# Windowed attention of the second layer as small products on parts of the array, and the chunk stage as one loop

## The edit

In the window stage each head's scores are a product of 16 (padded to 32) rows on one of six positions of the array. ScalarE makes two masked copies of the keys, with par as scale, in place of GpSimd's spreading. V is projected per window and per parity of heads. Probabilities are scaled in place, turned two heads at a time, and mixed in 12 products with 32 columns. The output product of a pair is made in the loop and shares a bank with mix. In the chunk stage the loop covers all blocks with semaphores counted up beforehand, and the KV copy stands ahead of the wait for the outer products. The row of ones is set in the scan stage. Weights are reordered on the host.

```diff
+            pe.wait_ge(primed, 1)
             apply_t(0, 0, False)
-            apply_t(1, 1, False)
-            outer(0, 0, False)
-            apply_p(0, 0, False)
-            with pe.Fori(0, I // 2 - 1) as u:
+            with pe.Fori(0, I // 2) as u:
                 for s in range(2):
-                    i = 2 * u + 1 + s
-                    apply_t(i + 1, s)
-                    outer(i, 1 - s)
-                    apply_p(i, 1 - s)
-                    turn_r(i - 1, s)
-            outer(I - 1, 1)
-            apply_p(I - 1, 1)
-            turn_r(I - 2, 0)
+                    i = 2 * u + s
+                    apply_t(i + 1, 1 - s)
+                    outer(i, s)
+                    apply_p(i, s)
+                    turn_r(i - 1, 1 - s)
             turn_r(I - 1, 1)
...
+                if i + 2 < I:
+                    copy_kv(i + 2)
+                elif i + 2 == I:
+                    a.copy(spare[:, 6:7], c.par[:, 0:1]).then_inc(kv_ready, 1)
                 a.wait_ge(mn_done, i + 1)
...
-                if i + 2 < I:
-                    copy_kv(i + 2)
...
+            g.memset(c.tT[HALF:HALF + 1, :, :], 1.0).then_inc(ones_row, 1)
+            g.wait_ge(ones_row, 1)
...
+        VRING, SRING, NJ = 4, 3, HH
         qs = c.sb("qs", [HALF, 2, 2, P], F32, scope)
-        ks = c.sb("ks", [HALF, 2, 2, P], F32, scope)
-        kbd = c.sb("kbd", [HALF, 2, 2, HH, P], F32, scope)
-        DIAG = HALF + HD
-        VRING = 4
-        vbd = c.sb("vbd", [P, VRING, 2, HH * DIAG], F32, scope)
-        sc = c.sb("sc", [P, 2, NH, WL], F32, scope)
-        pbd = c.sb("pbd", [P, 2, NH, 2 * WL], F32, scope)
-        mx = c.sb("wmx", [P, 2, NH], F32, scope)
-        sm = c.sb("wsm", [P, 2, NH], F32, scope)
-        PTs = c.sb("PTs", [P, NH, P], F32, scope)
+        ke = c.sb("ke", [HALF, 2, 2, 2, P], F32, scope)
+        vbd = c.sb("vbd", [P, VRING, 2, NJ, 2, HD], F32, scope)
+        sc = c.sb("sc", [P, SRING, NH, WL], F32, scope)
+        mx = c.sb("wmx", [P, SRING, NH], F32, scope)
+        sm = c.sb("wsm", [P, SRING, NH], F32, scope)
+        PTs = c.sb("PTs", [P, NJ, P], F32, scope)
...
                 ins.then_inc(qk_done, 1)
                 if w:
                     pe.wait_ge(v_taken, w)
-                for ci in range(2):
-                    ins = pe.matmul(c.ps[:, V, 0:D], c.tT[0:HALF, ci, tok], WT[0:HALF, 2, ci, :], start=(ci == 0), stop=(ci == 1))
+                for win in range(2):
+                    for ci in range(2):
+                        for e in range(2):
+                            ins = pe.matmul(c.ps[wn(e), V, win * HALF:(win + 1) * HALF],
+                                            c.tT[0:HALF, ci, w * P + win * WL:w * P + (win + 1) * WL],
+                                            WT[0:HALF, 2, ci, e * HALF:(e + 1) * HALF],
+                                            start=(ci == 0), stop=(ci == 1), skip_group_check=True)
                 ins.then_inc(v_done, 1)
 
             def scores(w):
                 r = w % 2
-                pe.wait_ge(kbd_ready, w + 1)
+                pe.wait_ge(qk_taken, w + 1)
                 if w:
                     pe.wait_ge(s_taken, w)
-                for win in range(2):
-                    for hf in range(2):
-                        ins = pe.matmul(c.ps[win * WL:(win + 1) * WL, S + hf, 0:HH * WL], qs[:, r, hf, win * WL:(win + 1) * WL],
-                                        kbd[:, r, hf, :, win * WL:(win + 1) * WL], start=True, stop=True)
+                for of in range(2):
+                    for gg in range(3):
+                        for win in range(2):
+                            ins = pe.matmul(c.ps[wn(win), S + gg, of * P:(of + 1) * P].rearrange("p (e k) -> p e k", e=2),
+                                            qs[sl(gg), r, of, wn(win)], ke[sl(gg), r, of, :, wn(win)], start=True, stop=True)
                 ins.then_inc(s_done, 1)
 
             def turn(w):
-                pe.wait_ge(p_ready, 2 * (w + 1))
+                pe.wait_ge(p_ready, w + 1)
                 if w:
                     pe.wait_ge(pt_ready, w)
-                for h in range(NH):
-                    ins = pe.transpose(c.ps[:, TP + h // 4, (h % 4) * P:(h % 4 + 1) * P], pbd[:, w % 2, h, :], c.ident[:, :])
+                for j in range(NJ):
+                    ins = pe.transpose(c.ps[:, TP + j // 4, (j % 4) * P:(j % 4 + 1) * P],
+                                       sc[:, w % SRING, 2 * j:2 * j + 2, :].rearrange("p e k -> p (e k)"), c.ident[:, :])
                 ins.then_inc(turned, 1)
 
             def mix(w):
                 pe.wait_ge(pt_ready, w + 1)
                 pe.wait_ge(v_taken, w + 1)
                 if w:
-                    pe.wait_ge(o_taken, w)
+                    pe.wait_ge(y_taken, w)
+                for of in range(2):
+                    for win in range(2):
+                        for gg in range(3):
+                            ins = pe.matmul(c.ps[sl(gg), O, of * P + win * WL:of * P + (win + 1) * WL],
+                                            vbd[:, w % VRING, win, gg * 2 + of, :, :].rearrange("p e d -> p (e d)"),
+                                            PTs[:, gg * 2 + of, wn(win)], start=True, stop=True)
+                ins.then_inc(o_done, 1)
+
+            def out_project(i):
+                pe.wait_ge(o_taken, i + 1)
                 for hf in range(2):
-                    for h in range(HH):
-                        ins = pe.matmul(c.ps[0:HALF, O, hf * P:(hf + 1) * P], vbd[:, w % VRING, hf, h * HALF:(h + 1) * HALF],
-                                        PTs[:, hf * HH + h, :], start=(h == 0), stop=(h == HH - 1))
-                ins.then_inc(o_done, 1)
-
-            pe.wait_ge(prep, 3)
+                    K = HALF + hf
+                    ins = pe.matmul(c.ps[:, O, Y_COL:Y_COL + D], oT[0:K, hf, i * P:(i + 1) * P],
+                                    WT[0:K, 3, hf, :], start=(hf == 0), stop=(hf == 1))
+                ins.then_inc(y_done, 1)
+
             pe.wait_ge(c.window_loaded, 16 * 5)
             project(0)
             project(1)
@@ -1402,56 +1422,25 @@
             project(2)
             scores(1)
             for w in range(NP):
-                turn(w)
                 if w + 3 < NP:
                     project(w + 3)
+                if w:
+                    out_project(w - 1)
+                turn(w)
                 if w + 2 < NP:
                     scores(w + 2)
                 mix(w)
-            pe.wait_ge(o_taken, NP)
-            for i in range(I):
-                if i >= 2:
-                    pe.wait_ge(y_taken, i - 1)
-                for hf in range(2):
-                    K = HALF + hf
-                    ins = pe.matmul(c.ps[:, O + i % 2, 0:D], oT[0:K, hf, i * P:(i + 1) * P],
-                                    WT[0:K, 3, hf, :], start=(hf == 0), stop=(hf == 1))
-                ins.then_inc(y_done, 1)
+            out_project(NP - 1)
 
         @block.gpsimd
         def _(g):
-            g.memset(vbd[:, :, :, :], 0.0).then_inc(prep, 1)
-            g.wait_ge(prep, 1)
-            g.memset(pbd[:, :, :, :], 0.0).then_inc(prep, 1)
-            g.wait_ge(prep, 2)
-            g.memset(oT[HALF:HALF + 1, :, :], 1.0).then_inc(prep, 1)
-
-            def keys(w):
-                r = w % 2
-                g.wait_ge(qk_taken, w + 1)
-                if w >= 2:
-                    g.wait_ge(s_done, w - 1)
-                    g.wait_ge(p_ready, 2 * (w - 1))
-                for hf in range(2):
-                    ins = g.tensor_tensor(kbd[:, r, hf, :, :], ks[:, r, hf, :].unsqueeze(1).to_broadcast([HALF, HH, P]),
-                                          c.hmask[:, :].unsqueeze(2).to_broadcast([HALF, HH, P]), ALU.mult)
-                ins.then_inc(kbd_ready, 1)
-
-            keys(0)
-            keys(1)
+            for r in range(VRING):
+                g.memset(vbd[:, r, :, :, :, :], 0.0).then_inc(prep, 1)
             for w in range(NP):
-                r = w % 2
+                r = w % SRING
                 g.wait_ge(summed, w + 1)
-                if w >= 2:
-                    g.wait_ge(turned, w - 1)
-                g.wait_ge(kbd_ready, min(w + 2, NP))
-                for win in range(2):
-                    rows = slice(win * WL, (win + 1) * WL)
-                    g.wait_ge(p_ready, 2 * w + win)
-                    g.tensor_tensor(pbd[rows, r, :, rows], sc[rows, r, :, :],
-                                    sm[rows, r, :].unsqueeze(2).to_broadcast([WL, NH, WL]), ALU.mult).then_inc(p_ready, 1)
-                if w + 2 < NP:
-                    keys(w + 2)
+                g.tensor_tensor(sc[:, r, :, :], sc[:, r, :, :],
+                                sm[:, r, :].unsqueeze(2).to_broadcast([P, NH, WL]), ALU.mult).then_inc(p_ready, 1)
...
-                    a.wait_ge(kbd_ready, w - 1)
                     a.wait_ge(s_done, w - 1)
                 src = c.ps[0:HALF, QK, :].rearrange("c (n f p) -> c n f p", n=2, f=2)
```

(143 more changed lines are left out.)

## The computation

```python
def step(S, inp):                       # L0, per chunk of 16 tokens, D = 16
    kk = jnp.einsum('bhid,bhjd->bhij', ki, ki)
    T = eye + jnp.where(strict, bi[..., :, None] * kk, 0.0)
    rhs = bi[..., None] * (vi - jnp.einsum('bhcd,bhde->bhce', ki, S))
    U = jax.scipy.linalg.solve_triangular(T, rhs, lower=True)
    O = jnp.einsum('bhcd,bhde->bhce', qi, S) + jnp.einsum('bhij,bhje->bhie', jnp.where(incl, qk, 0.0), U)
    S_new = S + jnp.einsum('bhcd,bhce->bhde', ki, U)
...
# L1: windows of 64 tokens, 12 heads of 16
q, k, v = (proj(Wq), proj(Wk), proj(Wv))
attn = jnp.einsum('bhwnld,bhwnmd->bhwnlm', q, k) / SCALE + rel_pos_bias[:, rel_coords]
p = jax.nn.softmax(attn, axis=-1)
o = jnp.einsum('bhwnlm,bhwnmd->bhwnld', p, v)
y = jnp.einsum('bchw,oc->bohw', o, Wo_w) + Wo_b[None, :, None, None]
```

## Baseline

| what | value |
| --- | --- |
| time, median of 3 runs | 840.25 us (834.67 to 840.32) |
| the profiled execution | 839.34 us, span 837.5 us |
| TensorE products busy | 631.5 us, 75% |
| TensorE weight loads busy | 559.9 us, 67% |
| VectorE, ScalarE, GpSimd busy | 330.7, 256.6, 289.6 us |
| granted TensorE clock, mean | 0.794 of full |
| L1393 mix, products | 45.8 us |
| L1436 keys, L1451 probabilities on GpSimd | 53.2, 47.0 us |

### Profiler output for the unedited kernel

One profiled execution on the slowest core, in us unless ns is written; L12 is line 12 of the kernel. 1 busy time (PEld: TensorE's weight loads), 2 busy tenths in 40 slices (PEclk: granted clock), 3 DMA queues, 4 the chain that ended last, 5 costly groups with the idle time before them and its releaser, 6 DMA issues. The chain is left out here.

```text
span 837.5 us, 27925 instructions
## 1 busy us (share of the span) xinstructions
PE 631.5 (75%) x12306; PEld 559.9 (67%) x12306; DVE 330.7 (39%) x863; ACT 256.6 (31%) x541; POOL 289.6 (35%) x306
## 2 busy tenths in 40 slices
PE   5968700567769697859998237999998757999992
PEld 3745600467759575849998236888877757999982
DVE  4444882234535245231111714656664441111112
ACT  4333410123335332302222213434431323444422
POOL 4335800001117600012332057687871202434420
PEclk9985955559985555559999558999999557999997
DMA  3000203000009820200111279000000201111115
GB/s 105 1 0 23 58 4 75 4 4 0 0 19 332 206 49 21 85 19 25 38 38 33 78 178 317 1 2 1 1 1 1 76 0 29 39 39 39 43 29 156
DMA packets 32170, 45.44 MB, mean 54 GB/s; under 512 B 4724, under 2 KB 25461, under 8 KB 32101
## 3 DMA queue, kind: packets, MB, share of 16 engines
q1 hardware_dynamic: 25044, 35.19, 14.0%
q0 software_dynamic: 4768, 7.87, 3.4%
q10 hardware_dynamic: 2288, 1.40, 0.7%
HBM read 30.46 MB, written 10.32 MB: 49 GB/s over the span
## 5 line engine op out<-in xcount | busy, mean ns | idle before, releaser
L1091 PE MATMUL ps<-xTb,w1sb 96*128 96x128 f32 (+1 forms) x552 | 67.1, 279 | 0.0
L541 PE MATMUL ps<-KV,Xp 32*32 32x32 f32 x1536 | 19.0, 207 | 62.1 <-DVE Xp L645 47.4
L1091 PEld LDWEIGHTS ps<-xTb,w1sb 96*128 96x128 f32 (+1 forms) x552 | 65.3, 195 | 0.0
L541 PEld LDWEIGHTS ps<-KV,Xp 32*32 32x32 f32 x1536 | 17.3, 119 | 65.8 <-issue 65.8
L1451 POOL TENSOR_TENSOR pbd<-sc,wsm 64x768 f32<-64x768 f32 x32 | 47.0, 1468 | 28.4 <-DVE wsm L1519 27.0
L1436 POOL TENSOR_TENSOR kbd<-ks,hmask 96x768 f32<-96x768 f32 x32 | 53.2, 1682 | 7.3 <-ACT ks L1472 5.0
L1393 PEld LDWEIGHTS ps<-PTs,vbd 128*96 128x96 f32 x384 | 42.3, 163 | 12.0 <-issue 7.8
L155 PE MATMUL ps<-ident,XN 128*96 128x128 f32 x96 | 27.5, 425 | 28.4 <-DVE XN L130 28.4
L1101 PE MATMUL ps<-W,hTb 128*128 x276 | 48.5, 326 | 0.0
L1393 PE MATMUL ps<-PTs,vbd 128*96 128x128 f32 x384 | 45.8, 276 | 3.2 <-DVE tT L1528 1.6
L1061 POOL DMA_INDIRECT y_b<-yob,invb x23 | 22.7, 987 | 73.5 <-DVE yob L1171 73.5
(11 more groups left out here) (279 smaller groups left out, 1449.0 us busy)
## 6 DMA issues: line engine op xcount, KB each, us to landing
W<-in_L_ffn_w SPq DMA_DIRECT2D x32, 576.0 KB, 17.5
A<-row SPq DMA_DIRECT2D x16, 102.0 KB
tT<-in_x SPq DMA_DIRECT2D x16, 96.0 KB, 3.7
b2b<-in_L_ffn_b SPq DMA_DIRECT2D x2, 768.0 KB, 17.7
y_a<-zeros SPq DMA_DIRECT2D x1, 1536.0 KB
xn_a<-XN SPq DMA_DIRECT2D x4, 384.0 KB, 2.5
XN<-y_a SPq DMA_DIRECT2D x4, 384.0 KB, 4.2
xn_b<-XN SPq DMA_DIRECT2D x4, 384.0 KB, 2.5
```

The source lines that it names most:

```text
L541: ins = pe.matmul(out[sl(r), h], Xp[sl(r), s, slot(h), :, :].rearrange("p e m -> p (e m)"), kv[sl(r), s, :, h, :], start=True, stop=True)
L1091: ins = pe.matmul(c.ps[:, self.H_BANK + 2 * s + f // 3, (f % 3) * P:(f % 3 + 1) * P], w1, self.xT[0:K, s, hf, :], start=(hf == 0), stop=(h ...
```

## A guess before measuring

TensorE was taken to set the window stage's pace before; after, a ring of waits gives 12 us periods. 840 + 27 (window stage) - 14 (chunk stage) - 5 (earlier clock) is about 848 us, range 820 to 876.

## On the chip

Run time went up by 4.6%.

The changed kernel takes 876.68 us (median of four runs, 871.05 to 879.37) against 837.99 us for the kernel before. The ratio is 1.0456, with a 95% interval of 1.0387 to 1.0525: slower by 4.6%.

A forecast was written before the change was run, and what follows sets the result against it.

The forecast's parts named there:

- The ring: Window stage: mix(w) waits for VectorE's add_y(w-1), so TensorE stands still 4.7 us after scores(w+2) in each period.
- TensorE's work per pair: Window stage: mix, projection, output products, turn and scores together estimated at 5.3 us per pair at full clock.
- The period: Window stage loop: 10.0 us at full clock, taken as 12 us because the pause costs clock; 13 periods.
- The opening: Window stage before the counted periods: the 13 periods were counted from scores(2) near 507 us.
- the tail: End of the window stage: 15 us after the 13 periods, ending the stage near 678 instead of 651.
- The strongest way to the other side: Window stage: clock stays full, period 9.7 us, stage ends 30 us earlier, about 818 us; faster by over 1% had 0.27.
- The chunk stage: Chunk stage gives back 14 us: 9 of 12.0 us KV-copy waits, 5 first-run code; up to 5 more if clock comes earlier.
- code run the first time: Some first-run code is removed by the change, counted as 5 us.
- The clears and the output pass: Window stage: waiting for GpSimd's clears (11 us) and most of the separate output pass (10 us) saved, inside the +27.

## Looking back

### Why the prediction had the direction and not the size

**The main cause of the measured 876.68 us is a ring of waits that the new order of VectorE closes, paid for twice: as a standstill of TensorE and by the clock that this standstill takes away.** In each pair VectorE waits for the scores of two pairs ahead, makes their softmax, then the sum of the next pair, and only then adds the output product of the pair before; mix waits for that add, and the next scores stand behind mix. TensorE idles 4.51 us in a pair, is granted 0.56 of its clock from 520 to 640 us, and the period is mostly 14.0 to 14.7 us against 7.95 before. With the add moved ahead of the softmax and nothing else changed, the kernel took 802.15 us and the period was 7.23 us. With the order kept and products that nobody reads put into the pause, it took 827.99 us at a period of 10.00 us and a clock of 1.00. The window stage took 219.5 us in the changed kernel, 169.6 with the pause filled and 141.4 with the add moved ahead: about 50 us go with the clock and another 28 with the ring.

**The ring (right).** The prediction read from the order of the statements that TensorE would stand still between scores and mix for four vector passes, a reciprocal and an add, 4.7 us. Measured: 4.51 us. The Trainium skill bears on why mix may not pass the add: "PSUM — Partial Sum Buffer", section "PSUM bank collisions raise a hardware error", says that two engines must not be on one bank in the same partitions at once, even at different addresses. Mix writes the bank out of which VectorE reads the output product. No run here shows such a collision; the traces show the wait that keeps them apart.

**TensorE's work per pair (right).** 5.3 us at full clock were estimated for mix, projections, output product, turn and scores. The run with products in the pause had a period of 10.00 us with 4.51 us between the end of the scores and mix, which leaves 5.5. Mix took 0.65 us at full clock (about 0.5 was estimated) and 2.86 before.

**The period (wrong).** This is the step that failed: "I take 12 us a period", a value between 10.0 us at full clock and 15.3, if all of the 5.3 us of work ran at half. The row of 2.82 us behind a pause was used to expect a loss and not to size it. From the first mix to the fourteenth the trace has 494.15 to 672.67 us, 13.7 us a period over 13 periods. That is 13 x 1.7 = 22 us more than the prediction counted. In seven of the 13 the work between two pauses ran at half clock to the end and took 10.1 us and not 5.3, a period of 14.65 us; in most others the clock came back for a part of it, at 14.0 us only for the scores and some of the turn. The opening at half clock, up to the first mix, took 25.9 us where 21 were counted, about 5 more; the tail took the 15 us that were forecast. Together this is the 27.5 us by which the stage was longer than forecast (219.5 against 192 us).

A 12 us period needs a clock that comes back within each burst of products. In the kernel before it did, behind the pause of 4.25 us and twelve turns of 2.82 us:

```profile
516.89 3.15 PE L1357 MATMUL ps<-tT,WT 96*96 96x128 f32 x16
519.87 0.82 PE L1364 MATMUL ps<-WT,tT 96*128 96x192 f32 x4
...
524.76 1.47 PE L1383 MATMUL ps<-ident,pbd 128*128 128x128 f32 x12
```

From 519.87 us on, 5.6 us after the products had begun again, they took their times at full clock. In the changed kernel the clock mostly stayed at half through 10.1 us of products. The pause has its part in this, as the clock was 0.97 and 1.00 in the steady pairs of the two runs in which it was gone or filled. But it is not all: in the opening TensorE hardly waited and yet ran at half for 25.9 us, up to and past these lines of the kernel after,

```profile
491.60 1.54 PE L1393 MATMUL ps<-ident,sc 128*128 128x128 f32 x6 [0.62 <-POOL sc L1442]
493.07 1.14 PE L1384 MATMUL ps<-ke,qs 32*64 32x128 f32 x24
```

while the kernel before was near full clock in its second projection (2.25 us, begun 4.8 us after the first). The new products are smaller, and that may be why the clock comes back later; no run tests this by itself, and it stays open.

The Trainium skill has the pattern on "TensorE: Matmul & The Clock Gate", section "HAM oscillation — how this bites in real kernels": pauses between bursts of products take the clock down again, and every burst then begins cold. The trace agrees: scores of 0.68 us, 4.51 us of pause, and behind it a mix of 1.07 us (0.65 at full clock) and a projection of 3.73 us (1.99).

**The strongest way to the other side (did not come, and can be seen).** A full clock and a period of 9.7 us were to give 818 us. The run with added products is nearly that case: 10.00 us and 827.99 us. It is 10 us above the 818 as its period is 0.3 us longer and its opening, mostly at half clock and with added products in it, took 31.4 us where 21 were counted. The mechanism was sized nearly right; the condition, a full clock in the changed kernel, was not met.

**The chunk stage (right).** 14 us were forecast, and up to 5 more by an earlier clock; the sum has both. With the old window stage put back the kernel took 825.04 us against 839.89, a gain of 14.9 us; in the changed kernel's own trace the scan stage begins 18.5 us earlier (229.29 against 247.78 us). The 12.0 us of waits for the KV copy gave way to 2.8 us of short waits for the next operand, the period fell from 4.72 to 4.14 us, and the clock from 149 to 187 us rose from 0.53 to 0.71. The 5 us that were forecast for code run the first time were not tested by themselves.

**The clears and the output pass (right, but inside the ring).** TensorE starts its first projection with the stage instead of waiting 11.6 us for GpSimd, and the 11.1 us of output products at the end are gone. Both are contained in the 219.5 us and outweighed there.

### What to carry to other kernels

When a product is moved into a loop and put in a bank that another product uses, look for the engine that empties it and where in that engine's order the emptying stands: an add with only 0.3 us of work, placed behind 4 us of other work, held all of TensorE, and moving it ahead took the kernel from 876.68 to 802.15 us. Price a recurring pause at both rates, at first with all work behind it at half clock: that the clock came back within a burst of products in the kernel before did not carry over to the changed one, where it mostly stayed at half up to the next pause. Adding products that nobody reads to a pause is a cheap way to see how much of a loss comes back with the clock.

### What the runs showed of the hardware that was not expected

- The clock mostly stayed at half through bursts of 10.1 us of products without a wait. With pauses of 4.51 us between such bursts the projection took 3.73 us in nearly every period, while in the kernel before the second projection behind the first wait already ran faster (3.73, then 2.25, then 1.99 us). The stage's opening ran at half for 25.9 us with hardly a wait. The reason for the difference is open; it was not tried apart.
- With the add moved ahead, three waits of TensorE remained in a period (0.28, 0.88 and 0.30 us), and the clock was 0.97 from 520 to 575 us; with products in the pause and one wait of 0.85 us it was 1.00 from 520 to 600 us.
- 24 records of 32-row or 32-column products overlap well: mix has a mean of 312 ns for one in the page after, and all 24 take 0.65 us at full clock and 1.07 at half, against 2.86 us for the 24 wide ones before.
